# Linear attention inside a fused transformer kernel: from groups of four heads to token tiles

**Trace summary.** How to read it: one execution, slowest core, us unless ns; L and a number is a source line. 1 busy time by engine, 2 the same in 40 slices (tenths; PEclk the granted TensorE clock), 3 DMA queues, 4 the chain that set the end, 5 groups by cost and what they waited for, 6 DMA issues and landing times. The chain is left out here.

```text
span 379.8 us, 5583 instructions; the slowest of 8 cores (374.5 to 379.8 us)
## 1 busy us (share of the span) xinstructions
PE 301.6 (79%) x2064; PEld 158.4 (42%) x2064; DVE 264.9 (70%) x634; ACT 208.4 (55%) x360; POOL 109.2 (29%) x117
## 2 busy tenths in 40 slices
PE   2584548575899986599995799787999986699995
PEld 1321434221332322267775456442332323267774
DVE  4899864679998842389567584559988833379564
ACT  1084101352676873598884341146776872698882
POOL 4498234999800000022122540130000000022121
PEclk9998555875899999599999699999899998599999
DMA  3469000000000000000000000000000000000000
GB/s 81 85 136 294 19 2 1 0 2 0 0 2 0 2 0 2 1 0 2 3 2 2 0 0 3 0 2 0 0 2 1 3 0 0 2 0 2 2 3 28
DMA packets 11946, 6.44 MB, mean 17 GB/s; under 512 B 3176, under 2 KB 10896, under 8 KB 11920
## 3 DMA queue, kind: packets, MB, share of 16 engines
q1 hardware_dynamic: 11920, 6.10, 6.3%
HBM read 5.83 MB, written 0.26 MB: 16 GB/s over the span
## 5 line engine op out<-in xcount | busy, mean ns | idle before, releaser
L1061 ACT ACTIVATE s_prob<-s_low 128x512 f32<-128x512 f32 x128 | 70.0, 604 | 33.6 <-PE s_low L1160 33.6
L952 DVE TENSOR_REDUCE s_mx<-s_raw 128x1 f32<-128x512 f32 x128 | 80.9, 682 | 10.4 <-PE s_raw L1131 9.9
L1131 PE MATMUL s_raw<-m_kz,s_q 128*128 128x512 bf16 x128 | 50.8, 411 | 14.6 <-DVE s_mx L952 10.3
L1160 PE MATMUL s_low<-s_q,m_kz 128*128 128x512 bf16 x128 | 49.3, 400 | 3.2 <-ACT s_q L1053 2.3
L1297 DVE TENSOR_TENSOR e_h_lo<-e_h_full,e_h_hi 128x512 bf16<-128x512 f32 x48 | 34.3, 728 | 24.8 <-ACT e_h_full L1400 24.7
L1393 ACT ACTIVATE e_h_hi<-e_hid,m_b 128x512 bf16<-128x512 f32 x64 | 44.8, 699 | 10.4 <-PE e_hid L1422 10.3
L896 POOL TENSOR_TENSOR s_rs<-s_va,m_half_pow 128x2 f32<-128x2 f32 (+1 forms) x10 | 7.6, 770 | 148.0 <-DVE s_va L1025 120.9
L1400 ACT ACTIVATE e_h_full<-e_hid,m_b 128x512 f32<-128x512 f32 x64 | 45.0, 703 | 0.0
L1436 PE MATMUL e_yps<-m_w_hi,e_h_hi 128*128 128x128 bf16 x232 | 39.7, 219 | 3.1 <-POOL e_h_lo L1479 3.1
L1479 POOL TENSOR_TENSOR e_h_lo<-e_h_full,e_h_hi 128x512 bf16<-128x512 f32 x16 | 18.7, 1168 | 81.2 <-ACT e_h_full L1400 81.2
L1437 PE MATMUL e_yps<-m_w_lo,e_h_hi 128*128 128x128 bf16 x232 | 39.7, 219 | 0.0
(11 more groups left out here) (324 smaller groups left out, 565.8 us busy)
## 6 DMA issues: line engine op xcount, KB each, us to landing
w_raw<-in_L_ffn_W SPq DMA_DIRECT2D x16, 256.0 KB, 6.2
m_x<-in_L_attn_x SPq DMA_DIRECT2D x1, 256.0 KB, 3.3
mx_phases<-in_L_attn_pos_phases SPq DMA_DIRECT2D x1, 256.0 KB, 4.9
out_x<-m_x SPq DMA_DIRECT2D x1, 256.0 KB, 2.3
m_w_g<-in_L_attn_Wg SPq DMA_DIRECT2D x1, 128.0 KB, 4.4
mx_w_raw<-in_L_ffn_weight SPq DMA_DIRECT2D x1, 64.0 KB, 2.7
m_ffn_bias<-in_L_ffn_bias SPq DMA_DIRECT2D x1, 64.0 KB, 4.3
m_w_pv<-in_L_attn_Wpv SPq DMA_DIRECT2D x1, 64.0 KB, 4.2
```

Source lines behind the costliest of these rows:

```text
L952: dve.tensor_reduce(mx[:, i, GH * g + j:GH * g + j + 1], raw[n % 3][:, :], AX.X, ALU.max)\
L1061: act.activation(prob[:, GH * i + j, :], low[n % 3][:, :], ACT.Exp).then_inc(exp_done.sem, 1)
L1131: pe.matmul(raw[n % 3][:, :], q1[:, g, i * P:(i + 1) * P], m.kz[:, j, g, :], start=True, stop=True).then_inc(s1_ps.sem, 1)
L1160: pe.matmul(low[n % 3][:, :], m.kz[:, j, g, i * P:(i + 1) * P], q2[:, n // HALF % 2, :], start=True, stop=True).then_inc(s2_ps.sem, 1)
```

**Starting point.**

- time, median of 3 executions: 380.38 us (380.25 to 380.91)
- span of the profiled execution, slowest core (core 5): 379.8 us
- spans of the 8 cores: 374.5 to 379.8 us
- busy over the span: PE, DVE, ACT, POOL: 79%, 70%, 55%, 29%
- linear phase: y_t copied by ACT, to the last addition to x: 211.5 to 244.4 us
- 219 to 224 us: PE, DVE, ACT, POOL busy, of 5 us: 4.29, 4.93, 4.01, 3.78
- 224 to 240 us: PE, DVE, ACT, POOL busy, of 16 us: 16.00, 8.66, 1.80, 0.17

**Task.**

```python
def _L1_attn_ref(X, Wq, Wv, q_norm_w, v_norm_w):     # X = layernorm(x), 512 x 128; H = 16 heads, d = 8
    K = X.reshape(B, L, H, d)
    Q = rms_norm_multihead((X @ Wq.T).reshape(B, L, H, d), q_norm_w)
    V = rms_norm_multihead((X @ Wv.T).reshape(B, L, H, d), v_norm_w)
    W = jnp.cumsum(jnp.einsum('blhd,blhe->blhde', K, V), axis=1)
    out = jnp.einsum('blhd,blhde->blhe', Q, W).reshape(B, L, D)
x = x + _L1_attn_ref(_layernorm(x, axis=-1), ...)
```

**Modification.** The linear phase goes by token tile and no longer by group of heads. The queries are masked into four copies: copy j keeps head j of each 32 features. A score matmul then contracts only 32 rows; 8 of them, alternating between two groups of rows and two PSUM banks, make one unit of 8 heads by 128 queries (1024 columns), and there are 8 units. The mask product is 1024 wide, on DVE for six units; units 3 and 5 are copied by ACT and masked by POOL. The normalized values lie in blocks of columns (`v_blk`, zeroed by POOL in the expert phase ahead), so that the results of one tile are one state matmul and 16 matmuls into 32 rows each, and ACT, PE and DVE finish a tile (128 columns) at a time. The sums of squares of queries and values come from PE (squares times a 0/1 matrix of heads); before, DVE reduced them. The inverse root is taken for values first, for queries later.

```diff
+            if out is None:
+                pool.memset(m.v_blk[:, :, :, :], 0.0).then_inc(blk_zero.sem, 1)
...
+    UNITS = 2 * NT
+    BY_POOL = (3, 5)
+    SHARE = tuple(n for n in range(UNITS) if n not in BY_POOL)
...
+        score = [ctx.enter_context(nc.psum_tensor(f"li_score{i}", [P, 2, S], F32)) for i in range(2)]
+        turn_ps = ctx.enter_context(nc.psum_tensor("li_turn", [P, S], F32))
+        qt_bank = ctx.enter_context(nc.psum_tensor("li_qt_bank", [P, S], F32))
+        val_ps = ctx.enter_context(nc.psum_tensor("li_val", [P, S], F32))
+        av = ctx.enter_context(nc.psum_tensor("li_av", [P, S], F32))
+        vt_bank, state_ps = av, val_ps
+        sums_bank = (turn_ps, qt_bank)
+        av_bank, turned_bank = (av, val_ps), (turn_ps, qt_bank)
...
+        def own_columns(i):
+            ap = m.v_blk[:, i, 0:1, 0:DH]
+            return bass.AP(tensor=ap.tensor, offset=ap.offset, ap=[ap.ap[0], [HC, GH], [D + DH, GH], [1, DH]])
...
+            def mask(n):
+                k = BY_POOL.index(n)
+                pool.wait_ge(plain_done.sem, plain_done.at(k + 1))
+                pool.tensor_tensor(masked[:, n, :, :], plain[:, k, :, :].rearrange("p b (j q) -> p (b j) q", q=P),
+                                   again(m.causal[:, :], 2 * GH), ALU.mult).then_inc(pool_mask.sem, 1)
+            for c in range(2):
+                pool.tensor_tensor(pair_cols[:, c, :], m.head_cols_wq[:, 2 * GH * c:2 * GH * c + GH],
+                                   m.head_cols_wq[:, 2 * GH * c + GH:2 * GH * (c + 1)], ALU.add).then_inc(pairs_done.sem, 1)
+            pool.wait_ge(pairs_done.sem, pairs_done.at())
+            pool.tensor_tensor(quad_cols[:, :], pair_cols[:, 0, :], pair_cols[:, 1, :], ALU.add).then_inc(quads_done.sem, 1)
+            mask(BY_POOL[0])
+            pool.wait_ge(rr_done.sem, rr_done.at(2))
+            pool.tensor_tensor(factors[:, :, :].rearrange("p t (h d) -> p t h d", d=DH),
+                               again(m.norm_wv[:, :], NT).rearrange("p t (h d) -> p t h d", d=DH),
+                               rr[:, QUERY, :, :].unsqueeze(3).to_broadcast([P, NT, H, DH]), ALU.mult)\
                 .then_inc(factors_done.sem, 1)
+            mask(BY_POOL[1])
...
+            def inverse_root(k):
+                own = slice(0, 1) if k == VALUE else slice(1, 2)
+                sums = sums_bank[k][:, 0:NT * H].rearrange("p (t h) -> p t h", h=H)
+                dve.wait_ge(root_done.sem, root_done.at(k + 1))
+                dve.reciprocal(r0[:, own, :, :], root[:, own, :, :]).then_inc(newton.sem, 1)
+                dve.wait_ge(newton.sem, newton.at(3 * k + 1))
+                dve.scalar_tensor_tensor(out=r0_sq[:, k, :, :], in0=r0[:, k, :, :], scalar=-0.5 / DH, in1=r0[:, k, :, :],
+                                         op0=ALU.mult, op1=ALU.mult).then_inc(newton.sem, 1)
+                dve.wait_ge(newton.sem, newton.at(3 * k + 2))
+                dve.scalar_tensor_tensor(out=r0_ms[:, k, :, :], in0=sums, scalar=EPS_RMS * DH, in1=r0_sq[:, k, :, :],
+                                         op0=ALU.add, op1=ALU.mult).then_inc(newton.sem, 1)
+                dve.wait_ge(newton.sem, newton.at(3 * k + 3))
+                dve.scalar_tensor_tensor(out=rr[:, k, :, :], in0=r0_ms[:, k, :, :], scalar=1.5, in1=r0[:, k, :, :],
+                                         op0=ALU.add, op1=ALU.mult).then_inc(rr_done.sem, 1)
+            def norm_values(i):
+                dve.wait_ge(rr_done.sem, rr_done.at(1))
+                dve.wait_ge(v_ps.sem, v_ps.at())
+                dve.tensor_tensor(own_columns(i), val_ps[:, i * D:(i + 1) * D].rearrange("p (r j d) -> p r j d", r=NG, d=DH),
+                                  rr[:, VALUE, i, :].rearrange("p (r j) -> p r j", r=NG).unsqueeze(3)
+                                  .to_broadcast([P, NG, GH, DH]), ALU.mult).then_inc(vn_done.sem, 1)
             def own_blocks():
-                dve.wait_ge(state_zero.sem, state_zero.at())
                 dve.wait_ge(state_sums.sem, state_sums.at())
-                dve.tensor_tensor(state[:, :, :, 0:DH], per_head(tile3(state_ps[:, 0:(NT - 1) * D], NT - 1)),
+                dve.tensor_tensor(state[:, :, :].rearrange("p t (h d) -> p t h d", d=DH),
+                                  state_ps[:, 0:(NT - 1) * D].rearrange("p (t h d) -> p t h d", t=NT - 1, d=DH),
                                   m.head_cols_wq[:, :].unsqueeze(1).unsqueeze(3).to_broadcast([P, NT - 1, H, DH]),
                                   ALU.mult).then_inc(state_done.sem, 1)
             def mask(n):
                 dve.wait_ge(s_ps.sem, s_ps.at(n + 1))
-                dve.tensor_tensor(masked[:, n, :, :], tile3(score[n % NS][:, :]), again(m.causal[:, :], GH), ALU.mult)\
-                    .then_inc(mask_done.sem, 1)
-            def store(g):
-                own = slice(DH * GH * g, DH * GH * (g + 1))
+                dve.tensor_tensor(masked[:, n, :, :], score[n % 2][:, :, :].rearrange("p b (j q) -> p (b j) q", q=P),
+                                  again(m.causal[:, :], 2 * GH), ALU.mult).then_inc(mask_done.sem, 1)
+            def store(i):
                 dve.wait_ge(factors_done.sem, factors_done.at())
-                dve.wait_ge(avt_ps.sem, avt_ps.at(g + 1))
-                dve.tensor_tensor(per_head(branch[:, :, own]),
-                                  avt[:, :].rearrange("p (t h c) -> p t h c", t=NT, c=HC)[:, :, :, 0:DH],
-                                  per_head(factors[:, :, own]), ALU.mult).then_inc(branch_done.sem, 1)
-                dve.wait_ge(branch_done.sem, branch_done.at(g + 1))
...
+            for j in range(GH):
+                dve.tensor_scalar(q_own[:, j, :], q_t[:, :], quad_cols[:, j:j + 1], None, ALU.mult).then_inc(own_done.sem, 1)
+            inverse_root(VALUE)
+            norm_values(0)
+            norm_values(1)
+            mask(0)
+            norm_values(2)
+            norm_values(3)
+            mask(1)
+            mask(2)
+            inverse_root(QUERY)
+            own_blocks()
+            mask(4)
+            store(0)
+            mask(6)
+            store(1)
+            mask(7)
+            store(2)
+            store(3)
...
+            def take_plain(n):
+                act.wait_ge(s_ps.sem, s_ps.at(n + 1))
+                act.activation(plain[:, BY_POOL.index(n), :, :], score[n % 2][:, :, :], ACT.Copy).then_inc(plain_done.sem, 1)
+            def take_values(i):
+                act.wait_ge(av_ps.sem, av_ps.at(i + 1))
+                act.activation(av_s[:, i, :], av_bank[i % 2][:, 0:P], ACT.Copy).then_inc(avs_done.sem, 1)
+            def roots(k):
+                act.wait_ge(sums_ps.sem, sums_ps.at(k + 1))
+                act.activation(root[:, k, :, :], sums_bank[k][:, 0:NT * H].rearrange("p (t h) -> p t h", h=H),
+                               ACT.Sqrt, bias=eps_rms[:, 0:1], scale=1.0 / DH).then_inc(root_done.sem, 1)
             act.activation(warm[:, :], m.half_pi[:, :], ACT.Sqrt)
             act.wait_ge(yt_ps.sem, yt_ps.at())
-            act.activation(y_t[:, :], score[0][:, :], ACT.Copy).then_inc(yt_done.sem, 1)
...
+            act.wait_ge(vt_ps.sem, vt_ps.at())
+            act.activation(sq[:, VALUE, :], vt_bank[:, :], ACT.Square).then_inc(sq_done.sem, 1)
+            act.activation(sq[:, QUERY, :], qt_bank[:, :], ACT.Square).then_inc(sq_done.sem, 1)
+            act.wait_ge(eps_done.sem, eps_done.at())
+            roots(VALUE)
+            roots(QUERY)
+            take_plain(BY_POOL[0])
+            take_values(0)
+            take_plain(BY_POOL[1])
+            for i in range(1, NT):
+                take_values(i)
...
+            def sums(k):
+                pe.wait_ge(sq_done.sem, sq_done.at(k + 1))
+                for i in range(NT):
+                    last = pe.matmul(sums_bank[k][:, H * i:H * (i + 1)], sq[:, k, i * P:(i + 1) * P], m.head_cols[:, :],
                                      start=True, stop=True)
-                last.then_inc(proj_ps.sem, 1)
+                last.then_inc(sums_ps.sem, 1)
             def scores(n):
-                g, i = n // NT, n % NT
-                if i == 0:
-                    if g == 0:
-                        pe.wait_ge(first_heads.sem, first_heads.at())
-                    elif g < NG - 1:
-                        pe.wait_ge(next_heads.sem, next_heads.at(GH * g))
-                    else:
-                        pe.wait_ge(last_heads.sem, last_heads.at())
-                if n >= NS:
-                    pe.wait_ge(mask_done.sem, mask_done.at(n - NS + 1))
-                pe.matmul(score[n % NS][:, :], y_t[:, i * P:(i + 1) * P],
-                          q_heads[:, i, GH * g:GH * (g + 1), :].rearrange("p h q -> p (h q)"), start=True, stop=True)\
-                    .then_inc(s_ps.sem, 1)
+                i, rows_of = n // 2, (n % 2 * 2, n % 2 * 2 + 1)
+                if n == 0:
+                    pe.wait_ge(own_done.sem, own_done.at())
+                if n >= 2 and n - 2 in SHARE:
```

(169 more changed lines are left out.)

58 lines of the change are left out of this document (13 added, 45 removed).

**Outcome.** Change in run time: -1.4%.

The changed kernel takes 376.67 us in the median of 4 executions (before 380.64); one of them, at 392.31 us, had a die slowed down as a whole and is left out of the ratio: 0.9863, with a 95% interval from 0.9828 to 0.9897. Of 380.64 us, that is 5.2 us less (3.9 to 6.5); the two medians as they stand differ by 4.0.

The account below looks back on a forecast made before the run. PE was taken to bound the linear phase from about 224 us; DVE's 16.5 us from 214.9 plus about 6 for hand-overs ended it near 237.5 against 244.4, 6.5 to 7 less: 374.0 us, range 370.8 to 378.5.

Parts of the forecast that it names:

- The bound: Linear phase from about 224 us: PE bounds it, scores holding PE for 13.9 us and masks holding DVE for 10.9.
- the row groups: Scores in the linear phase: two groups of 32 rows overlap, about 1.0 us a unit, 8 us in all.
- a sum of 17 us: PE's work after 217.4 us: scores 8, results 4.4, with state, turning and sums about 17 us.
- The time that was added up: DVE's work from 214.9 us: 16.5 us, plus about 6 for hand-overs; last addition ends near 237.5, total 374.0 us.
- 6 us added for hand-overs: Linear phase: two banks of scores make PE and DVE wait for each other, about 6 us.
- Masks and stores: DVE in the linear phase: six 1024-wide masks of about 1.2 us, 7.3 in all; four stores, 2.3 us.
- The clock, the step that failed: PE in the linear phase keeps full clock, as 1.26 us busy of 2 kept it at 244 us.
- strongest danger: PE idle between units gets 0.50 clock, row groups overlap little: 17 us become about 28, time 384; slower given 0.09.
- The start: From the copy of y_t to the first mask: about the time of before was counted on.
- The sum: Linear phase from y_t to the last addition: 26.0 us, from 211.5 to 237.5.

**Why the prediction was right, and where it was not.**

**The main cause.** The kernel takes 5.2 us less by the ratio. The mean span of its cores fell by 5.1 us, and the linear phase holds 4.6 of them (37.6 to 33.0 us). It gains because PE sets the pace in the last part of the phase, from DVE's product that makes the state to the last addition to x, and the token-tile form gives it 7.1 us less to do there. At full clock that part fell from 19.20 to 12.13 us, and PE's busy time in it from 17.76 to 10.61. From the start of each kind of matmul to the start of the next, before and after: scores 8.5 and 4.4 us, state matmuls 3.1 and 1.2, transposes of the results 2.0 and 1.0, results 4.1 in both. The scores went from 10 steps of 512 columns (five units' worth) to 4 units of 1.09 us; the state matmuls from 12 to 3, the transposes from 16 to 4. Each time PE work was put back into the changed kernel, the part grew by what it added to PE's busy time: with four times the state matmuls and transposes by 3.3 us (3.3 busy), with scores over all 128 rows again, and nothing else changed, by 2.2 us (2.2 busy). The 1.6 us that are left are close to the one unit of scores (1.7 us in the old form) that now lies ahead of the state product; that piece is moved, and not saved.

**The bound.** The prediction read from the rows of before that PE bounds the phase from about 224 us on. Right, and it holds after the change too, for the last part: added PE work came back whole. It named the row groups as the source of the gain and counted state and turning only within a sum of 17 us. The state matmuls and transposes, which the denser blocks cut to a quarter, were a piece of the same size or larger: put back, 3.3 us against 2.2. The 17 us themselves were too few: PE was busy for 21.4 us from the first sums of squares (217.9 us) on, with 10.9 instead of 8 us of scores.

**The time that was added up.** The time of 374.0 us did not come from that bound. It came from DVE's work, 16.5 us from the copies of the queries on, with 6 us added for hand-overs, for which no row was given. Measured on the profiled core, DVE worked 14.7 us there (the copies of the queries took 1.7 instead of 2.45) and waited 10.7. That allowance is the term that was mis-sized, since nearly all of these waits were for PE (8.1 us) or for ACT's root of PE's sums (2.3 us); DVE's smaller work took back 1.8 us of it. That the sum came so near is in part luck.

**Row groups at once.** Taken as overlapping, about 1.0 us a unit; measured 1.09 at full clock. With the four matmuls of one group issued before the four of the other, a unit took 1.63 us and the kernel 1.0154 of before, part of it through longer stretches at a clock of 0.50: without the alternating order this form doesn't pay. The Trainium skill (TensorE: Matmul & The Clock Gate, Part 3, "The mechanism") says that weight loads overlap running matmuls only where the group of rows differs; both measurements agree with that.

**Masks and stores.** For a mask product of 1024 columns 1.2 us were forecast and 1.22 measured; for the product of 128 columns that scales a tile's results, 0.28 and 0.28.

**The clock, the step that failed.** The prediction took PE to run at full clock once it had risen, because a stretch in which PE was busy for 1.26 of 2 us had kept it. Instead every core got 0.50 again, on the profiled core from 221.5 to 228.3 us, over more than two score units and the state sum, which took 2.7 us instead of 1.6. PE had not been idle: between the rise and the fall its records start at most 0.21 us apart, and they are mostly matmuls of 16 columns and of 32 rows. The fall never came in the phase with scores over 128 rows, nor with 18 dense matmuls added whose output nobody reads. With 10 of them it came on three cores of eight, and the part from the first mask to the state product then took 3.1 us more than on the other five of the same execution. The prediction named a fall to 0.50 as its strongest danger, but for another reason (PE idle between units) and together with row groups that overlap little, 10 us in all. Neither of these came; the fall cost about 2 us, by an estimate from the traces, and on six of the eight cores the clock returned before the last part.

**The start.** From the copy of y_t to the first mask I counted on about the time of before; it took 2.0 us more. The sums of squares now stand on PE ahead of the first scores, for 1.0 us. The first mask now stands on DVE behind the inverse root of the values and two of their blocks, which wait for these sums: on the profiled core DVE did them from 219.41 to 221.18 us, and then the mask. Before, the first mask went ahead of the inverse root, so a part of the 2.0 us is work that moved. The clock's first rise comes later after the copy of y_t too (6.1 us in the mean of the cores, 4.4 before): this part took 8.5 us on the core with the earliest rise (4.7 us) and 9.5 on the two with the latest (6.8 us).

**The gain not foreseen.** 1.0 us came from the head: before, POOL zeroed a state buffer while DVE normalized x, and two of DVE's instructions took 1.44 us instead of 0.64. The change needs no such zeroing. With it put back alone, the head took 4.68 us again. The zeroing of the value blocks, which now lies in the expert phase ahead, showed no clear cost: the linear phase began at 204.7 us in the mean of the cores both before and after, with single cores from 202.8 to 208.3.

**The sum.** From y_t to the end the prediction had 26.0 us (211.5 to 237.5); it took 29.3 in the mean of the cores (32.9 before). The clock, the start and the waits for PE took the 3.3 us more; how they divide was not measured apart. The head gave back 1.0. The time of 376.67 us lies inside the range and 2.7 above the 374.0 forecast.

**What to carry to other kernels.**

Where PE sets the pace, count its matmuls by how many output rows and columns carry something: zero-padded blocks cost state products and transposes in full, and packing them was worth at least as much as the row groups (3.3 us against 2.2 when each was taken back). Alternate the groups of rows in the order of issue, one matmul each: 1.09 us a unit against 1.63. Price a wait by the engine that it waits for: the 6 us added to DVE's work were 10.7. And before trading dense matmuls for thin ones, look at what the granted clock does around them: here it cost about 2 us (an estimate) beside a gain of 7.1 us in the last part.

**What the runs showed of the hardware.**

- The granted clock fell to 0.50 on all 8 cores after matmuls of 16 columns and on 32 rows whose records start at most 0.21 us apart. Score matmuls over all rows, in the same places, kept it at 1.00.
- One program, one execution, with 10 dense fill matmuls: five cores kept the clock and three lost it. The three were not the slowest of the eight (373.8 to 374.6 us, against 375.4 and 375.3 on two cores that kept it), as those two had begun the phase later.
- A 1.38 us zeroing on POOL (128x1536) stretched two DVE normalizations from 0.64 to 1.44 us. The Trainium skill (SBUF — State Buffer, "Who interferes with whom") says that DVE, in a mode that uses two ports, and GpSimd share a pair of ports, that whichever issues first holds it for its whole instruction while the other waits, and that `tensor_scalar`, the operation here, can enter such a mode. The trace with the zeroing put back agrees: POOL started 0.09 us ahead of DVE, and DVE finished 0.14 us after POOL did (208.62 against 208.48).
- The 8 score matmuls of a unit took 1.63 us with one group of 32 rows after the other and 1.09 us in turns, a factor of 1.5.
